# A mixture-of-experts layer with attention: all tokens routed first, expert tiles during the scatters, expert rows gathered per token during the attention

**Profiler page.** The page is one execution under the profiler, slowest core; times in us unless marked ns, Lnnn a source line. Parts: engine busy times, 40 slices in busy tenths (PEclk is TensorE's granted clock), DMA queues, the critical chain, the costliest instruction groups (busy, mean ns, idle before and its releaser), DMA issues.

```text
span 458.1 us, 10160 instructions
## 1 busy us (share of the span) xinstructions
PE 323.2 (71%) x2093; PEld 265.2 (58%) x2093; DVE 287.1 (63%) x1161; ACT 230.3 (50%) x716; POOL 287.9 (63%) x312
## 2 busy tenths in 40 slices
PE   3876989986998798048769597686869868990000
PEld 2445866873786487037667486675758757770000
DVE  6996775581678534127558577474767647880596
ACT  1563746653585453027547476474747647780000
POOL 3047777777777774716767777676776677777000
PEclk9897999999999999559889989898998889995555
DMA  6101111111111494937987878788787978830896
GB/s 181 30 29 50 53 53 47 52 52 52 54 54 53 85 152 93 295 98 191 280 250 225 241 208 258 198 258 231 207 258 209 267 222 240 256 110 0 289 393 235
DMA packets 74410, 74.58 MB, mean 163 GB/s; under 512 B 12458, under 2 KB 66136, under 8 KB 74388
## 3 DMA queue, kind: packets, MB, share of 16 engines
q1 hardware_dynamic: 47716, 49.23, 38.3%
q0 software_dynamic: 9216, 16.94, 11.0%
q10 hardware_dynamic: 17456, 8.16, 6.7%
HBM read 53.07 MB, written 23.30 MB: 167 GB/s over the span
## 4 chain that ended last, share of the span: by engine, by line
POOL 26%; issue 19%; PE 17%; DMA 14%; DVE 12%; ACTq 7%; ACT 4%; POOLq 1%; SPq 0%; DVEq 0%
POOL slots L370 24%; DMA parts<-ye,xg 11%; PE mid L599 6%; PE big L591 5%; PE big L592 4%; ACTq L790 4%; DVE ya L1179 2%; ACT xgT L763 2%; ACTq L798 2%; PE big L584 2%; POOL parts L377 2%; DVE yb L1181 2%; DVE xs L1184 2%; ACT ye L774 1%; DVE bnst L838 1%
## 5 line engine op out<-in xcount | busy, mean ns | idle before, releaser
L377 POOL DMA_INDIRECT parts<-ye,xg x160 | 157.0, 982 | 69.8 <-issue 36.0
L370 POOL DMA_INDIRECT slots<-pay,pos x128 | 127.1, 993 | 64.6 <-issue 42.4
L591 PE MATMUL big<-xgT,wx 128*128 128x128 f32 x320 | 75.1, 319 | 39.1 <-ACT xgT L763 38.2
L774 ACT ACTIVATE ye<-mid,xg 128x128 f32<-128x128 f32 x160 | 58.8, 368 | 78.9 <-PE mid L599 39.5
L591 PEld LDWEIGHTS big<-xgT,wx 128*128 128x128 f32 x320 | 53.1, 208 | 48.8 <-issue 26.8
L599 PE MATMUL mid<-wx,hw 128*128 128x128 f32 x320 | 75.2, 319 | 1.4 <-DVE hw L1145 0.8
L763 ACT ACTIVATE xgT<-big,bias_s 128x128 f32<-128x128 f32 x160 | 57.8, 361 | 20.1 <-PE big L584 20.1
L592 PE MATMUL big<-xgT,wx 128*128 128x128 f32 x320 | 67.0, 294 | 0.0
L1145 DVE SCALAR_TENSOR_TENSOR hw<-hl,sl 128x128 f32<-128x128 f32 x160 | 45.6, 285 | 32.8 <-ACT sl L769 31.3
L599 PEld LDWEIGHTS mid<-wx,hw 128*128 128x128 f32 x320 | 52.1, 204 | 15.0 <-DVE hw L1145 9.0
L584 PE MATMUL big<-ident,xg 128*128 128x128 f32 x160 | 46.9, 293 | 16.0 <-DMA xg<-slots 16.0
(11 more groups left out here) (153 smaller groups left out, 417.0 us busy)
## 6 DMA issues: line engine op xcount, KB each, us to landing
wx<-experts SPq DMA_DIRECT2D x160, 193.0 KB
yl<-parts SPq DMA_DIRECT2D x16, 512.0 KB, 10.9
xg<-slots ACTq DMA_DIRECT2D x91, 65.0 KB
xg<-slots SPq DMA_DIRECT2D x69, 65.0 KB
parts<-ye,xg POOLq DMA_INDIRECT x160, 3.4
slots<-pad_rows SPq DMA_DIRECT2D x33, 65.0 KB
xs<-x SPq DMA_DIRECT2D x4, 512.0 KB, 4.9
slots<-pay,pos POOLq DMA_INDIRECT x128
```

What stands on the lines that cost most here:

```text
L370: pool.indirect_dma_start(slots, bass.IndirectOffsetOnAxis(pos[:, n:n + 1], 0), pay[:, n, :], None, bounds_check=slot_limit, oob_is_err=Fa ...
L377: pool.indirect_dma_start(parts, bass.IndirectOffsetOnAxis(xg[:, u, DEST:DEST + 1].bitcast(U32), 0), ye[:, u, :], None, bounds_check=part_ ...
L591: pe.matmul(big[:, u % 2, 512:512 + P], wx[:, u, 0:D], xgT[:, u % 2, :], start=True, stop=True)
L774: act.activation(ye[:, u, :], mid[:, u % 2, 0:D], ACT.Copy, scale=xg[:, u, WEIGHT:WEIGHT + 1])\
```

**Timings so far.**

| what | before |
|---|---|
| time, median of 3 runs | 460.64 us |
| profiled execution: its time / its span | 460.15 us / 458.1 us |
| busy share of the span: PE, DVE, ACT, POOL | 71%, 63%, 50%, 63% |
| 128 scatters to `slots` (L370): busy, mean | 127.1 us, 993 ns |
| 160 stores to `parts` (L377): busy, mean | 157.0 us, 982 ns |
| VectorE SCALAR_TENSOR_TENSOR of 128x128 in SBUF (L1145), mean | 285 ns |
| granted clock, 66 to 96 us / 200 to 300 / 300 to 400 / 425 to 458 us | 1.00 / 0.91 / 0.93 / 0.50 |
| DMA from 200 to 300 us / 300 to 400 us | 225 / 240 GB/s |
| chain that ended last: POOL, issue, PE, DMA, DVE | 26%, 19%, 17%, 14%, 12% |

**Task.**

```python
xn = layernorm(x)                                   # x: 4 x 1024 x 128, float32
# attention, one head of 128
Q, K, V = xn @ wq + bq, xn @ wk + bk, xn @ wv + bv
scores = Q @ K.T / sqrt(128)
scores = where(col <= row + 1, -1e9, scores)        # a query sees only the keys after the next one
attn = softmax(scores) @ V @ wo + bo
# experts: 32 of them, each token goes to 4
t = rmsnorm(xn) * norm_scale
vals, idx = top_k(t @ gate_w.T + gate_b, 4);  w = softmax(vals)
for each token and each of its 4 experts e:         # w1: 32 x 256 x 128, w2: 32 x 128 x 128
    h1 = t @ w1[e].T + b1[e]
    glu, lin = min(h1[::2], 7), clip(h1[1::2], -7, 7)
    ffn += w * ((glu * sigmoid(1.702 * glu) * (lin + 1)) @ w2[e].T + b2[e])
return x + attn + xn + ffn
```

**Patch.** All four batches are normalised, routed and counted first. The plan then knows how many rows each expert has after every half batch, and orders the tiles by the half batch with which they become full: nine levels, the last for what is left. The row payload is gone: GpSimd scatters the tokens' rows themselves, and SyncE loads a tile's rows once its half batch has been dispatched. Tiles are worked in pairs; `w2` and `b1` of all experts are held in SBUF. A tile's unweighted rows go by plain DMA to `ys`, in slot order. Once the needed tiles have been stored, GpSimd gathers four rows for each token by indirect DMA into a ring of 64 blocks, and VectorE multiplies each by its weight and adds it. The attention of all four batches comes after the tiles. The diff is cut to its core.

```diff
+        def fetched_row(n):
+            n %= RING
+            return tt[:, n, :] if n < TILES else fetched_s[:, n - TILES, :]
...
+            ys_v = ys.rearrange("(t p) d -> p t d", p=P)
+            def keep(it, q):
+                sp.dma_start(ys_v[:, bass.ds(it * U + 2 * q, 2), :], ye[:, 2 * q:2 * q + 2, :]).then_inc(kept[q], 16)
...
+            def load_rows(pair, r0, r1, need):
+                sp.reg_alu(half_reg, need, 1, ALU.max)
+                sp.wait_ge(dispatched, half_reg)
+                for u, r in ((2 * pair, r0), (2 * pair + 1, r1)):
+                    sp.dma_start(xg[:, u, :], slots[bass.ds(sp.snap(r, min_val=0, max_val=DUMMY), P), :])\
+                      .then_inc(rows_in[pair], 16)
...
+            def step(it, q, weights, rows):
+                sp.wait_ge(y_done, it * NP + q + 1 + HS)
+                keep(it, q)
+                if rows:
+                    load_rows((q + ROWS_AHEAD) % NP, row_reg[2 * q], row_reg[2 * q + 1], need_reg[q])
+                if weights:
+                    load_weights(2 * q, expert_reg[2 * q])
+                    load_weights(2 * q + 1, expert_reg[2 * q + 1])
+            def landed(it, q):
+                sp.wait_ge(kept[q], 16 * it + 16)
+                sp.sem_inc(tiles_done, 2)
...
-                    for n in range(HALF * g, HALF * g + HALF):
-                        pool.indirect_dma_start(slots, bass.IndirectOffsetOnAxis(pos[:, n:n + 1], 0),
-                                                pay[:, n, :], None, bounds_check=slot_limit, oob_is_err=False)\
-                            .then_inc(scattered[g], 16)
-                    pool.indirect_dma_start(parts, bass.IndirectOffsetOnAxis(xg[:, u, DEST:DEST + 1].bitcast(U32), 0),
-                                            ye[:, u, :], None, bounds_check=part_limit, oob_is_err=False)\
-                        .then_inc(returned[u], 16)
+            def dispatch(h):
+                pool.wait_ge(scattered[h], 16 * HALF)
+                pool.sem_inc(dispatched, 1)
+            for h in range(HALVES):
+                b, g = h // 2, h % 2
+                pool.wait_ge(tt_done, BT * b + 4 * g + 4)
+                pool.sem_inc(pool_go, 1)
+                pool.wait_ge(addressed, ADDRESS * b + POS_AT[g])
+                pool.sem_inc(pool_go, 1)
+                for m in range(HALF):
+                    if m == 4 and h > 0:
+                        dispatch(h - 1)
+                    n = SPREAD * b + HALF * g + m
+                    pool.indirect_dma_start(slots, bass.IndirectOffsetOnAxis(pos[:, n:n + 1], 0),
+                                            tt[:, n // K, :], None).then_inc(scattered[h], 16)
+            pool.wait_ge(padded, 16 * (E + 1))
+            dispatch(HALVES - 1)
+            for t in range(TILES):
+                if t % BT == 0:
+                    pool.wait_ge(placed, t // BT + 1)
+                if t == 0:
+                    pool.wait_ge(planned, PLAN_NEEDED)
+                    pool.wait_ge(tiles_done, pool.value_load(needed[0:1, 0:1], min_val=U, max_val=U + SLOT_TILES))
+                if t == TILES - BT // 2:
+                    pool.wait_ge(tiles_done, pool.value_load(needed[0:1, 1:2], min_val=U, max_val=U + SLOT_TILES))
+                if t >= RING // K:
+                    pool.wait_ge(summed, t - RING // K + 1)
+                pool.sem_inc(pool_go, 1)
+                for n in range(K * t, K * t + K):
+                    pool.indirect_dma_start(fetched_row(n), None, ys, bass.IndirectOffsetOnAxis(back[:, n:n + 1], 0))\
+                        .then_inc(fetched[t], 16)
...
+            ranks(0)
+            count(0)
+            for r in range(1, BATCHES - 1):
+                rows_T(r)
+                logits(r)
+            count(1)
+            rows_T(BATCHES - 1)
+            logits(BATCHES - 1)
+            ranks(1)
+            count(2)
+            ranks(2)
+            count(3)
+            ranks(3)
...
+            def tile_H(it, q, ahead):
+                n, pair = it * NP + q + ahead, (q + ahead) % NP
+                tile_upto(pe, xg_done, n + 1)
+                pe.wait_ge(weights_in[pair], 32 * (it + (q + ahead) // NP) + 32)
+                tile_upto(pe, l_done, 2 * n - 2)
+                for i in range(2):
+                    for w in range(2):
+                        at = 512 + 256 * i + P * w
+                        last = pe.matmul(big[:, pair % 2, at:at + P], wx[:, 2 * pair + i, P * w:P * w + P],
+                                         xgT[:, pair % 2, P * i:P * i + P], start=True, stop=True)
+                last.then_inc(h_ps, 1)
+            def tile_Y(it, q):
+                n = it * NP + q
+                tile_upto(pe, hw_done, n + 1)
+                tile_upto(pe, y_done, n - 1)
+                for i in range(2):
+                    e = pe.snap(expert_reg[2 * q + i], min_val=0, max_val=E - 1)
+                    last = pe.matmul(mid[:, q % 2, P * i:P * i + P], hw[:, q % 2, P * i:P * i + P],
+                                     w2_s[:, bass.ds(e * D, D)], start=True, stop=True)
+                last.then_inc(y_ps, 1)
...
+            project_v(0)
             scores(0, 0)
             scores(0, 1)
+            pe.wait_ge(weighed, 1)
+            for c in range(BATCHES):
+                attend(c, c + 1 if c + 1 < BATCHES else None)
...
+            def tile_E(it, q, ahead):
+                n, pair = it * NP + q + ahead, (q + ahead) % NP
+                tile_upto(act, y_ps, n + 1)
+                act.wait_ge(tiles_done, 2 * n + 2)
+                act.copy(ye[:, 2 * pair:2 * pair + 2, :].rearrange("p s n -> p (s n)"), mid[:, pair % 2, 0:256])\
+                   .then_inc(y_done, 1)
...
+            def sums(t0, n):
+                if t0 == 0:
+                    dve.wait_ge(weighing, 8)
+                for t in range(t0, t0 + n):
+                    if t % BT == 0:
+                        dve.wait_ge(acc_done, t + BT)
+                        dve.wait_ge(b2_added, 2 * (t // BT) + 2)
+                for k in range(K):
+                    for i in range(n):
+                        t = t0 + i
+                        if k == 0:
+                            dve.wait_ge(fetched[t], 16 * K)
+                        else:
+                            dve.wait_ge(summing, 3 * t0 + (k - 1) * n + i + 1)
+                        dve.scalar_tensor_tensor(xs[:, t, :], fetched_row(K * t + k), wk[:, t, k:k + 1], xs[:, t, :],
+                                                 ALU.mult, ALU.add).then_inc(summing if k < K - 1 else summed, 1)
...
+            experts_of(0)
+            addresses(0, 0)
+            moments(3, 4)
+            scales(1, BATCHES)
+            assert n_stat[0] == SCALED[1]
+            addresses(0, 1)
             folded_weights()
+            experts_of(1)
+            experts_of(2)
+            experts_of(3)
+            make_plan()
+            addresses(1, 0)
+            addresses(1, 1)
+            place(0)
+            addresses(2, 0)
+            addresses(2, 1)
+            addresses(3, 0)
+            addresses(3, 1)
...
+            token_weights()
+            place(1)
...
+            expert_weights()
+            attend(0, 1)
+            place(2)
+            place(3)
+            attend(1, 2)
+            for t in range(0, BT, 2):
+                sums(t, 2)
+            attend(2, 3)
+            for t in range(BT, 2 * BT, 2):
+                sums(t, 2)
+            attend(3, None)
+            for t in range(2 * BT, TILES):
+                sums(t, 1)
```

More of the change, by code:

```diff
@@ L37 @@
 SLOT_TILES = 160
-ROW = D + 2
-DEST, WEIGHT = D, D + 1
-NOWHERE = 1 << 20
 DUMMY = E * CAP
[L42 to L47, removed]
+SPREAD = K * BT
+HALF = SPREAD // 2
+HALVES = 2 * BATCHES
+LEVELS = HALVES + 1
+BLOCKS = LEVELS * E
 SCALE = float(D) ** -0.5
@@ L52, with layer @@
 EPS = 1e-5
[L53 to L59, removed]
-PADS = 8
-PLAN = 15
+U = 16
+NP = U // 2
+PAIRS = SLOT_TILES // 2
+LOOPS = SLOT_TILES // U
+ROWS_AHEAD = 6
+HS = 8
+SEEN_LAG = 4
+RING = 64
+PLAN_COLS = 3
+PADS = 8
+ROUTE = 4
+INDEX, HOT, PAIRED, MEMBER = 1, 2, 3, 4
+ADDRESS = 6
+MASKED_AT, RANK_AT, POS_AT = [1, 4], [2, 5], [3, 6]
+PLAN_ROWS, PLAN_NEEDED, PLAN = 23, 24, 36
 PT_AT = [0, 2, 4, 6, 8, 9, 10, 11, 12]
[L65 to L68, removed]
+def layer(nc, x, wqkv, bq, bk, bv, wo, bo, norm_scale, gate_wT, gate_b, w1, w2, b1, b2, out):
+    slots = nc.dram_tensor("slots", [DUMMY + P, D], F32).ap()
+    ys = nc.dram_tensor("ys", [SLOT_TILES * P, D], F32).ap()
+    plan_dram = nc.dram_tensor("plan", [2 * P, PLAN_COLS], I32).ap()
     ctx = ExitStack()
@@ L219, in layer @@
         y_ps, y_done = sem("y_ps"), sem("y_done")
[L220 to L224, removed]
+        kept = [sem(f"kept{q}") for q in range(NP)]
+        tiles_done = sem("tiles_done")
+        fetched = [sem(f"fetched{t}") for t in range(TILES)]
+        summing, summed = sem("summing"), sem("summed")
+        stored = sem("stored")
+        NCONST, NTABLES = 10, 2
@@ L303, in _ @@
```

(199 more changed lines are left out.)

893 lines of the change are left out of this document (352 added, 541 removed).

**Predicted.** GpSimd's scatters, then SyncE's transfer issue, were to bound the tile loop, with attention on TensorE behind it. Tile loop end 285, start and attention 134, VectorE's work 10, last sums 21 and store 3 gave 453 us, range 430 to 482.

**After the run.** Change in run time: +41.0%.

The changed kernel takes 650.28 us (median of 4 runs, 648.62 to 653.32), the kernel before beside it 461.01 us: the ratio is 1.410, 95% interval 1.4035 to 1.4171. The change costs 189 us.

The account below looks back on a forecast made before the run.

Parts of the forecast that it names:

- 64 x 1.35 = 86 us, so the tile loop ends near 285 us: Tile loop after the last dispatch near 198 us: 64 tiles left, paced by SyncE issuing five transfers a pair.
- the slow rival: SyncE's transfers with register loads and waits need 1.6 us a tile, attention 36 us a batch: 477 us; chance of slower 0.41.
- Tiles are held by the dispatches: Tile loop during the scatters: tiles start near 78 us, about 96 of 160 are full before the last dispatch near 198 us.
- the start: Between the tile loop and the first attention batch: 9 us.
- a batch of attention: Behind the tiles on TensorE: 33 us each for three batches, with the next batch's projections and first scores.
- the last batch: Attention batch without a successor, behind the tiles: 26 us.
- VectorE's other work: Weights, places and earlier sums between the attention batches: perhaps 10 us.
- sums and store: Kernel's end: the last 16 tiles' sums as chains of 64 operations, about 21 us, and the store, 3 us.

**Why the prediction was wrong.**

The forecast was 453 us, faster than before; the kernel takes 650 us. Of the 197 us between, 167 lie in the tile stage (forecast to end near 285 us, ended at 451.7) and 28 behind it (forecast 168 us, measured 196.4).

**The main cause: SyncE's queue, which feeds the tile loop, sets its pace, by register loads that stop it in every pass and by the issue of five transfers a pair of tiles.** A pass of 16 tiles takes 36.1 us. With the registers loaded once ahead of the loop (so that the later passes repeat the first one's tiles, with as many transfers and products) it took 23.8 us and the kernel 550.1 us. With ScalarE issuing the row blocks as well it took 18.2 us and the kernel 498.5 us. These two together are 152 of the 189 us that the change costs. With only half of each weight transfer moved, as many in number, the pass took 37.8 us, so bytes don't set it. TensorE's clock doesn't set it either: it was granted 0.74 of 2.4 GHz on average in a pass of the changed kernel, with its long idle stretches, and 1.00 in the pass of 23.8 us, with the same products. What the clock adds is small: the first products behind a stop take 2.07 us at a granted clock of 0.50 (1.2 GHz), where they take 1.06 us at 1.00 (2.4 GHz).

**The step that failed: "64 x 1.35 = 86 us, so the tile loop ends near 285 us".** It took 64 tiles to be left at the last dispatch and gave each the issue of its transfers, five a pair at 0.53 us. That price was nearly right: 2.85 us a pair, 1.42 us a tile. It left out the loads of registers. Each pass loads 40 registers on SyncE (8.2 us of loads in a gap of 9.5 us without a transfer; 1 us was left of that gap with the loads gone), 16 on TensorE (4.0 us) and, beside these, 16 on VectorE (3.8 us). SyncE's loads and the other two lie one after another in the chain, because SyncE stores the eighth pair only when TensorE and VectorE have passed their own loads, and loads its registers after that: eight pairs, SyncE's stop and the wait for the eighth pair make 22.8 + 9.5 + 4.1 = 36.4 us against the 36.1 measured. The sum had named register loads only in the slow rival, and had given that 1.6 us a tile where 2.26 were measured.

**The rows of the kernel before had the price.** There each pass of SyncE's loop has two loads of 20 words that follow one another, and ScalarE's has one of 13 registers from every second word of the plan (ns: shortest, median, longest):

```profile
L284 SPq TENSOR_LOAD <-plan_row x16: 1196/1250/1385, 179.5 to 376.8; - x16
L790 ACTq TENSOR_LOAD <-plan_row x7: 2831/2956/3068, 204.3 to 368.4; - x7
```

That is 1.25 / 20 = 0.06 us a register for words side by side, and 2.96 / 13 = 0.23 us for spread ones. With the change every load picks every third or sixth word: by the second price the 40 registers on SyncE make 9 us a pass, and with the 16 on TensorE and the 16 on VectorE it would be 72 x 0.23 = 17 us if all stood in line. With the plan laid out column by column, and otherwise only the plan's store split in three, SyncE's load of 16 registers fell from 3.26 to 0.97 us and TensorE's from 4.04 to 1.14 us, while VectorE's stayed at 3.85 us; the stop was 5.0 us, the pass 30.1 us and the kernel 601.8 us.

The Trainium skill, "Runtime: NRT & Kernel Launch", section "Instruction fetch mechanics", states about 200 ns a register, in bulk too, for the loads of registers that the runtime puts in. Here the loads are the kernel's own, from SBUF, and SyncE's 3.26 / 16 = 0.20 us a register for spread words agrees with that, while 0.97 / 16 = 0.06 us for words side by side is far less.

**"Tiles are held by the dispatches" was wrong too, as a result of this.** The forecast had 96 tiles done at the last dispatch of scattered rows, near 198 us; the scatters did end there (the last was issued at 196.8 us), but the third pass of the loop had only begun, at 195.2 us, with 32 tiles stored. The overlap that the change was made of hid 32 tiles and not 96. The first tile also came at 99.6 us, not 78: storing the plan and reading it back took from 82.1 to about 88 us, and the first 34 registers from there to 95.8 us.

**Behind the tiles terms were mis-sized.** The forecast gave the start 9 us, a batch of attention 33 us, the last batch 26 us, and 10 us for VectorE's other work between them. The first batch's transposes begin 16.3 us after the tiles; the batches take 34.9, 40.3, 40.1 and 35.1 us from there on, 150 us where the forecast had 125 + 10; sums and store follow with 30 us for 24. So of the 28 us the batches are 15, the start 7 and the end 6. TensorE's own 33 us was right: from the first batch's second output block to the second's it took 40.4 us, and 33.1 us with the gather positions worked out ahead of the tile loop, where the kernel took 644.1 us. But VectorE works through 9 us of positions, or in the two later batches through 8.5 us of sums, behind the second row maximum of a batch, and TensorE then runs out of work. Two waits of TensorE, ahead of the first batch for the experts' weights and in a batch with sums:

```profile
468.00 1.96 PE L557 MATMUL mid<-ident,prob 128*128 128x128 f32 x8 [4.36 <-DVE comb L1139]
555.44 1.51 PE L557 MATMUL mid<-ident,prob 128*128 128x128 f32 x6 [4.50 <-ACT probT L782]
```

Only the stop by the positions was taken away in a run. That the sums hold the two later batches in the same way, by about 7 us each, is read from such rows and not shown by an experiment.

**What was right, and what the trade is without the stops.** The scatters ran back to back at 1.26 us each, and the gathers at 1.25 us, as expected, and the gathers did end together with the last sums. With the registers loaded once and the rows issued by ScalarE the tile loop ended at 303.7 us, 19 us behind the forecast, but 191.6 us followed, where in the kernel before 44 us follow the tiles. So even then the kernel, at 498.5 us and with the later passes' own waits for their rows left out, stays 39 us behind the 459.6 us of before: the attention that was hidden under the scatters is a stage of its own now. No run took that part away, so this last piece is an account from the traces and not shown by an experiment.

**What to carry to other kernels.**

Count a loop's register loads like transfers: by engine, by pass, and by whether they stand in line with the queue that feeds the loop; a queue that issues every transfer of a loop is an engine with a busy share of its own, though the profile doesn't give it one. Keep values that are loaded together in words that follow one another, and look in the old trace for the price of each form of sequencer work before multiplying it (here the rows of the tile that holds the plan list every load; elsewhere it shows as idle time put down to "issue"). When work is moved from under one stage to behind another, size the moved stage with all that then shares its engines.

The Trainium skill, "DMA: Bandwidth & Descriptors", section "Issuing engines are not separate DMA queues", says that issuing from several engines saves only the time to initiate, "which is usually small relative to the DMA itself". Here one transfer's issue was small beside its own time too, about 2.85 / 5 = 0.57 us against 2.0 to 2.2 us from issue to landing. But the transfers overlapped and the issues on one queue did not: moving two of five transfers a pair to ScalarE, with the registers loaded once in both kernels, brought the pass from 23.8 to 18.2 us and the kernel from 550.1 to 498.5 us.

**What the runs showed of the hardware that I had not expected.**

- A load of 16 registers on SyncE took 3.26 us from every third word of a row in SBUF and 0.97 us from words side by side; on VectorE it took 3.85 us either way.
- A transfer of half the rows took longer to issue: two transfers of 64 rows of 1 KB 1.17 us on SyncE's queue, two of 128 rows 0.86 us.
- GpSimd's indirect gather, 0.94 us at the median, twice took 6.6 and 7.3 us, both times begun inside VectorE's 32 multiply-adds of eight tiles' sums, which run for 8.5 us without a pause (from 544.07 and 584.18 us), and ended 0.8 us after them:

```profile
546.78 6.59 POOL L448 DMA_INDIRECT tt<-ys,back  x1 [25.80 <-issue]
...
586.18 7.30 POOL L448 DMA_INDIRECT tt<-ys,back  x1 [0.30 <-issue]
```

  Six variants of the changed kernel were run, and each has two such gathers as well, of 6.0 to 6.8 us. In the last sums, which take 0.36 us each with a short wait between them, the gathers kept to 0.94 to 1.06 us. The Trainium skill, "GPSIMD Engine Reference", section "Specifications", lists GpSimd's way to SBUF as shared with VectorE, with contention from VectorE instructions with two SBUF inputs; the two long gathers fit that, though no run here changed the sums to test it.
- After a stop of 4 us or more TensorE's products of a pair (the eight matmuls of the two first layers) take 1.9 to 2.1 us where they otherwise take 1.06 us, so a stop also slows the products behind it. The granted clock was 0.50 (1.2 GHz) in the two groups from 251.16 and 254.30 us and 1.00 (2.4 GHz) in the one from 256.88 us.
